# The last batch's output projection split by pairs of heads: three pairs in the last six periods, the fourth behind the last attention

### What does this kernel compute?

```python
xg = xf.reshape(b, NUM_GROUPS, c // NUM_GROUPS, s)
mean, var = xg.mean(axis=(2, 3)), xg.var(axis=(2, 3))
xn = ((xg - mean) * rsqrt(var + EPS)).reshape(b, c, s) * norm_g + norm_b
qkv = einsum('oc,bcs->bos', qkv_w, xn) + qkv_b
q, k, v = split(qkv, 3, axis=1)                       # 8 heads of 64
w = softmax(einsum('bhct,bhcs->bhts', q * scale, k * scale))
a = einsum('bhts,bhcs->bhct', w, v).reshape(b, c, s)
h = einsum('oc,bcs->bos', proj_w, a) + proj_b
return xf + h
```

### What does the change do?

A projection part of the last batch is computed in two pieces. The first ("t", nine matmuls: the three pairs of heads 0 to 2) runs as the dense chunk of the last six periods for parts 0 to 5, and between the periods and the last attention for parts 6 and 7. ScalarE drains it with scale and bias into `part_sums`, which lies in the room of `xn`, and GpSimd adds the residual there. The second ("l", three matmuls: the fourth pair) runs behind the last attention. Its sum onto `part_sums` is made by VectorE straight from PSUM for six parts, and by ScalarE and GpSimd for parts 1 and 3; each part is stored from its own place. The reciprocal of the last row sums moves into the last period.

```diff
--- before.py
+++ after.py
...
+PARTIAL = 6
+LAST_SCALED = [1, 3]
...
+    def partial_chunk(j):
+
+        return (j, "t", 0, j - PERIODS + PARTIAL)
+
     def signals_of(first, last):
 
         kept = [d for d in DENSE if not (first and d[1] == "p") and not (last and d[2] == 4)]
+        if last:
+            kept += [partial_chunk(j) for j in range(PERIODS - PARTIAL, PERIODS)]
...
-        if (b == 0 and chunk[1] == "p") or (b == B - 1 and chunk[2] == 4):
+        if b == B - 1 and j >= PERIODS - PARTIAL:
+            return partial_chunk(j)
+        if b == 0 and chunk[1] == "p":
...
+        xn_end = xn[:].rearrange("p a b c -> p (a b c)").bitcast(F32)
+        part_sums = xn_end.rearrange("p (n s) -> p n s", s=HALF)
...
+        def last_drained(part):
+
+            return (last_scaled, LAST_SCALED.index(part) + 1) if part in LAST_SCALED \
+                else (last_sum[0], last_number(part))
+
+        def last_number(part):
+            return len([n for n in range(part + 1) if n not in LAST_SCALED])
...
+                elif kind == "t":
+                    o, n0 = proj_place(part)
+                    if part == 0:
+                        pe.wait_ge(att_lo, HB * b + 5)
+                    if part == CT:
+                        pe.wait_ge(att_lo, HB * b + 6)
+                        pe.wait_ge(att_moved, 32 * b + 32)
+                    for c in range(CT - 1):
+                        last = split_product(bank, lambda i: w_proj[:, i, c, o * P:(o + 1) * P],
+                                             lambda i: att[:, i, c, n0:n0 + HALF], c, CT - 1)
+                elif kind == "l":
+
+                    o, n0 = proj_place(part)
+                    if part % CT == 0:
+                        pe.wait_ge(att_lo, HB * B - 1 + part // CT)
+                    last = split_product(bank, lambda i: w_proj[:, i, CT - 1, o * P:(o + 1) * P],
+                                         lambda i: att[:, i, CT - 1, n0:n0 + HALF], 0, 1)
...
+            for part in range(PARTIAL, N_PROJ):
+                dense_chunk(B - 1, (0, "t", 0, part), last_proj_bank(part))
             pe.wait_ge(pT_lo, 4 * PERIODS * B)
             pe.wait_ge(att_scaled, HB * B - 1)
             for s in range(ST):
                 attend(HB * B - 1, s, s == ST - 1)
             for part in range(N_PROJ):
+
+                if part in (2, 3):
+                    pe.wait_ge(part_biased, part + 5)
                 if part >= 4:
-                    pe.wait_ge(proj_biased, N_PROJ * (B - 1) + part - 3)
-                dense_chunk(B, (0, "p", 0, part), last_proj_bank(part))
+                    pe.wait_ge(*last_drained(part - 4))
+                dense_chunk(B, (0, "l", 0, part), last_proj_bank(part))
...
+                if kind == "t":
+                    o, _ = proj_place(part)
+                    nc.scalar.activation(part_sums[:, part, :], bank[:, :], ACT.Identity,
+                                         bias=out_bias[:, o:o + 1], scale=QKV_SCALE).then_inc(part_biased, 1)
...
-            for part in range(N_PROJ):
-                drain_dense(B, base + part + 1, (0, "p", 0, part), last_proj_bank(part))
+            for part in range(PARTIAL, N_PROJ):
+                drain_dense(B - 1, base + part - PARTIAL + 1, (0, "t", 0, part), last_proj_bank(part))
+            base += N_PROJ - PARTIAL
+            for n, part in enumerate(LAST_SCALED):
+                act.wait_ge(dense_done, base + part + 1)
+                act.wait_ge(out_free[n], 16 + 64 * (B - 1))
+                nc.scalar.activation(out_sb[:, n, :], last_proj_bank(part), ACT.Copy, scale=QKV_SCALE)\
+                    .then_inc(last_scaled, 1)
...
+                if final and j == PERIODS - 1:
+                    invert_sums(HB * B - 1)
...
-            invert_sums(HB * B - 1)
             att_split_hi(HB * B - 2)
             scale_att(HB * B - 1)
             att_split_hi(HB * B - 1)
+            base = dense_count(B - 1, *signals_of(False, True)[-1][1:]) + N_PROJ - PARTIAL
+            for part in [n for n in range(N_PROJ) if n not in LAST_SCALED]:
+                dve.wait_ge(dense_done, base + part + 1)
+                dve.wait_ge(part_ready, part + 1)
+                nc.vector.scalar_tensor_tensor(part_sums[:, part, :], last_proj_bank(part), QKV_SCALE,
+                                               part_sums[:, part, :], ALU.mult, ALU.add).then_inc(last_sum[0], 1)
...
+            def add_to_partial(part):
+
+                pool.wait_ge(res_loaded[part % 2], 64 * (B - 1) + 16 * (part // 2) + 16)
+                pool.wait_ge(part_biased, part + 1)
+                nc.gpsimd.tensor_tensor(part_sums[:, part, :], part_sums[:, part, :], resid[:, part % 2, :], ALU.add)\
+                    .then_inc(part_ready, 1)
...
+            for part in range(PARTIAL, N_PROJ):
+                add_to_partial(part)
             att_split_lo(HB * B - 1)
-            for part in range(N_PROJ):
-                add_residual(B, part)
+            for n, part in enumerate(LAST_SCALED):
+                pool.wait_ge(last_scaled, n + 1)
+                pool.wait_ge(part_ready, part + 1)
+                nc.gpsimd.tensor_tensor(part_sums[:, part, :], part_sums[:, part, :], out_sb[:, n, :], ALU.add)\
+                    .then_inc(last_sum[1], 1)
...
+            def load_last_residual(part):
+                o, n0 = proj_place(part)
+                if part < 2:
+
+                    sp.wait_ge(out_ready, N_PROJ * (B - 1))
+                else:
+                    sp.wait_ge(part_ready, part - 1)
...
+            load_last_residual(PARTIAL)
             rows_from_dram(HB * B - 1)
-            for part in range(2):
-                load_residual(B, part)
+            load_last_residual(PARTIAL + 1)
             for part in range(N_PROJ):
-                store(B, part)
-                if part + 2 < N_PROJ:
-                    load_residual(B, part + 2)
-
+                o, n0 = proj_place(part)
+                if part in LAST_SCALED:
+                    sp.wait_ge(last_sum[1], LAST_SCALED.index(part) + 1)
+                else:
+                    sp.wait_ge(last_sum[0], last_number(part))
+                sp.dma_start(row(out, B - 1)[o * P:(o + 1) * P, n0:n0 + HALF], part_sums[:, part, :])\
+                    .then_inc(last_out, 16)
+
+            sp.wait_ge(last_out, 16 * N_PROJ)
```

More of the change, by code:

```diff
@@ L222, in attention_block @@
         pT_lo = sem("pT_lo")
+        part_biased = sem("part_biased")
+        part_ready = sem("part_ready")
+        last_scaled = sem("last_scaled")
+        last_sum = [sem("last_sum0"), sem("last_sum1")]
+        last_out = sem("last_out")
         recip_clear = sem("recip_clear")
@@ L268, in drained @@
                 return proj_biased, N_PROJ * b - N_PROJ + part + 1
+            if kind == "t":
+                return part_biased, part + 1
             if kind == "g":
@@ L493, in drain_dense @@
                         .then_inc(proj_biased, 1)
+                    return
+                if kind == "t":
+                    o, _ = proj_place(part)
+                    nc.scalar.activation(part_sums[:, part, :], bank[:, :], ACT.Identity,
+                                         bias=out_bias[:, o:o + 1], scale=QKV_SCALE).then_inc(part_biased, 1)
                     return
@@ L730, in period @@
                 chunk = chunk_at(b, j - 1)
-                if chunk and chunk[1] != "p":
+                if chunk and chunk[1] not in "pt":
                     qkv_split_hi(b if j else b - 1, chunk)
@@ L849, in period @@
                 before, chunk = chunk_at(b, j - 1), chunk_at(b, j)
-                if before and before[1] != "p":
+                if before and before[1] not in "pt":
                     qkv_split_lo(b if j else b - 1, before)
@@ L853, in period @@
                     add_residual(b, chunk[3])
+                if chunk and chunk[1] == "t":
+                    add_to_partial(chunk[3])
                 if j % 4 == 1 and J >= 8:
@@ L931, in load_residual @@
                 sp.dma_start(resid[:, part % 2, :], row(x, b - 1)[o * P:(o + 1) * P, n0:n0 + HALF])\
+                    .then_inc(res_loaded[part % 2], 16)
+            def load_last_residual(part):
[4 more added lines that the diff above has]
+                    sp.wait_ge(part_ready, part - 1)
+                sp.dma_start(resid[:, part % 2, :], row(x, B - 1)[o * P:(o + 1) * P, n0:n0 + HALF])\
                     .then_inc(res_loaded[part % 2], 16)
@@ L977, in period @@
                         store(at_batch, chunk[3])
-                    ahead = DENSE[j + 1] if j + 1 < PERIODS else None
-                    if t % 2 and ahead and ahead[1] == "p" and not first:
+                    ahead = chunk_at(b, j + 1) if j + 1 < PERIODS else None
+                    if t % 2 and ahead and ahead[1] == "p":
                         load_residual(b, ahead[3])
+                    if t % 2 and ahead and ahead[1] == "t":
+                        load_last_residual(ahead[3])
```

(11 more changed lines are left out.)

### What does the profiler show before the change?

One profiled execution on the slowest core, in us unless ns is written; L12 is line 12 of the kernel. 1 busy time (PEld: TensorE's weight loads), 2 busy tenths in 40 slices (PEclk: granted clock), 3 DMA queues, 4 the chain that ended last, 5 costly groups with the idle time before them and its releaser, 6 DMA issues.

```text
span 3464.0 us, 93557 instructions
## 1 busy us (share of the span) xinstructions
PE 3413.0 (99%) x39536; PEld 1970.2 (57%) x39536; DVE 2951.4 (85%) x4427; ACT 2656.4 (77%) x4745; POOL 928.3 (27%) x794
## 2 busy tenths in 40 slices
PE   6999999999999999999999999999999999999998
PEld 3655556555555555555555555555655556555554
DVE  8888888888888888888888888888888888888885
ACT  5787877878778787777877778787787877878775
POOL 3222322323223232222323223232232322323222
PEclk9999999999999999999999999999999999999999
DMA  3122221222312223121222212222122221222112
GB/s 119 35 57 74 69 84 37 81 72 66 88 38 80 66 66 90 49 82 50 71 87 60 82 43 81 72 65 87 35 78 75 68 84 38 84 68 65 54 35 83
DMA packets 218658, 235.20 MB, mean 68 GB/s; under 512 B 27776, under 2 KB 153728, under 8 KB 218240
## 3 DMA queue, kind: packets, MB, share of 16 engines
q1 hardware_dynamic: 218240, 229.22, 22.9%
HBM read 136.33 MB, written 34.08 MB: 49 GB/s over the span
## 4 chain that ended last, share of the span: by engine, by line
PE 97%; DVE 2%; ACT 0%; DMA 0%; POOL 0%; issue 0%; POOLq 0%; SPq 0%; DVEq 0%; ACTq 0%
PE turned L295 39%; PE scores L359 22%; PE att_acc L368 21%; PE turned L380 14%; DVE pT L650 1%; DVE neg_max L642 1%; PE scores L295 0%; ACT pT L533 0%; DMA out<-out_sb 0%; POOL xn L822 0%; DVE stats L606 0%; DMA resid<-x 0%; POOL out_sb L836 0%; DMA pT<-x 0%; PE scores L306 0%
## 5 line engine op out<-in xcount | busy, mean ns | idle before, releaser
L642 DVE TENSOR_REDUCE neg_max<-scores 128x1 f32<-128x1024 f32 x1024 | 1251.3, 1222 | 458.2 <-PE scores L359 449.6
L533 ACT ACTIVATE pT<-turned 128x512 f16<-128x512 f32 x2048 | 1111.4, 595 | 482.8 <-PE turned L380 478.2
L650 DVE TENSOR_TENSOR pT<-turned,pT 128x512 f16<-128x512 f32 x2048 | 1308.6, 680 | 4.3 <-ACT pT L533 4.2
L522 ACT ACTIVATE probs<-scores,neg_max 128x1024 f32<-128x1024 f32 x1024 | 1144.2, 1117 | 9.3 <-DVE neg_max L642 7.3
L359 PE MATMUL scores<-k_nat,q_nat 64*128 64x512 f16 x3072 | 839.2, 380 | 3.3 <-ACT probs L522 2.5
L359 PE MATMUL scores<-k_swap,q_swap 64*128 64x512 f16 x3072 | 839.1, 380 | 0.1
L380 PEld LDWEIGHTS turned<-ident,probs 64*128 64x128 f32 x16384 | 670.5, 139 | 225.8 <-DVE pT L650 26.0
L368 PE MATMUL att_acc<-pT,v_sb 128*64 128x512 f16 x6144 | 765.8, 384 | 3.0 <-DVE att L661 2.5
L295 PE MATMUL turned<-xn,w_qkv 128*128 128x512 f16 x3048 | 702.0, 380 | 0.0
L380 PE MATMUL turned<-ident,probs 64*128 64x64 f32 x16384 | 675.0, 222 | 18.7 <-DVE pT L650 18.7
L295 PEld LDWEIGHTS turned<-xn,w_qkv 128*128 128x128 f16 x3048 | 277.7, 98 | 317.3
(11 more groups left out here) (75 smaller groups left out, 1615.8 us busy)
## 6 DMA issues: line engine op xcount, KB each, us to landing
x_in<-x SPq DMA_DIRECT2D x240, 256.0 KB, 3.3
q_swap<-q_nat SPq DMA_DIRECT2D x256, 128.0 KB, 2.3
recip_rows<-recip_dram SPq DMA_DIRECT2D x256, 128.0 KB, 3.1
resid<-x SPq DMA_DIRECT2D x128, 256.0 KB, 3.7
out<-out_sb SPq DMA_DIRECT2D x128, 256.0 KB, 2.1
k_swap<-k_nat SPq DMA_DIRECT2D x128, 128.0 KB, 2.3
recip_dram<-recip_turned SPq DMA_DIRECT2D x512, 1.0 KB
att<-att_spare SPq DMA_DIRECT2D x32, 256.0 KB, 3.3
```

Source lines behind the costliest of these rows:

```text
L522: nc.scalar.activation(probs[:, t % 2, :], scores[:, t % 2, :], ACT.Exp, bias=neg_max[:, t % 4:t % 4 + 1], accum_out=row_sum[:, t // 8 % 2 ...
L533: nc.scalar.activation(pT[:, half % 2, 0, :, tile, q0:q0 + HD], turned_bank(J, bank).rearrange("p (s q) -> p s q", q=HD), ACT.Copy)\
L642: nc.vector.tensor_reduce(neg_max[:, t % 4:t % 4 + 1], scores[:, t % 2, :], AX.X, ALU.max, negate=True).then_inc(max_ready, 1)
L650: nc.vector.tensor_tensor(part[1], turned_bank(J, bank).rearrange("p (s q) -> p s q", q=HD), part[0], ALU.subtract).then_inc(pT_lo, 1)
```

### How long did it take before?

| | before |
|---|---|
| median of 3 runs | 3465.1 us (3462.86 to 3465.75) |
| the profiled execution's own time | 3465.75 us |
| its span | 3464.0 us |
| PE busy | 3413.0 us (99%) |
| DVE busy | 2951.4 us (85%) |
| ACT busy | 2656.4 us (77%) |
| POOL busy | 928.3 us (27%) |
| chain that ended last | PE 97%, DVE 2% |

### Faster or slower?

The kernel needs nearly the same time, 0.3% less.

| | before | after |
|---|---|---|
| median, runs side by side | 3463.4 us (3462.86 to 3465.98, 7 runs) | 3453.3 us (3452.71 to 3456.15, 7 runs) |
| ratio to before | | 0.997, 95% interval 0.9960 to 0.9979 |
| the profiled execution's own time | 3465.75 us | 3453.3 us |
| its span | 3464.0 us | 3451.6 us |
| PE busy | 3413.0 us | 3407.8 us |

The kernel is 10.1 us faster, 0.3%. The profiled execution of before lies 2.3 us above the median of before here, so the difference of the two spans, 12.4 us, is larger than that of the medians.

A forecast was written before the change was run, and what follows sets the result against it. TensorE bounds periods with twelve matmuls, VectorE the last six, and everything behind them is exposed. From 3465.1 us, +3.5 ahead and -15.5 behind the last attention gave 3453, put down as 3453.5 us, range 3450 to 3459.

The forecast's parts named there:

- Fuller periods: Last six periods: nine matmuls need 5.96 us on TensorE, so the six take 35 us, 4 more than before.
- Two products ahead of the attention: Between the periods and last attention: two products add 3.9 us but cover the wait of 1.9, so +2 us.
- The attention: Last attention: TensorE kept busy up to it gives the full clock, 48 matmuls in about 5.3 us, -2.7 us.
- Behind the attention: After the last attention: last sum near 6.3 us, last store near 11, so 26.5 us become 11, -15.5 us.
- The way in which it could have ended not faster: Nine-matmul periods stretch to 7.5 us, stores queue to 16: 3465 us; overall chances 0.09 within 0.2%, 0.04 slower.
- The term for the clock: Last attention: 8.01 us at a mean granted clock of 0.66 becomes about 5.3 at full clock, -2.7 us.

### Why was the prediction right?

The forecast was 3453.5 us, the measurement 3453.3. The kernel before read 3465.1 us in the three runs that the forecast stood on and 3463.4 in the seven beside the new kernel, so the measured gain is 10.1 us where 11.6 were forecast. That the two times agree to 0.2 us is in part luck. The terms of the sum came to -12 us, which gives 3453.1, put down as 3453.5; the stretches of the two profiles came to -12.6. And the profile that the terms were read from belongs to an execution of 3465.75 us, not to one of 3465.1. The two misses are of one size and cancel.

The main cause of the outcome: behind the last attention the program has nothing to overlap with, and that stretch shrank from 26.5 to 10.3 us, for 3.7 us more ahead of it. Two limits stood in that stretch one over the other, 20.8 us of TensorE's products and a chain of output buffers, each held until its store has landed, of about the same size (19.6 us in a kernel that has the residuals added already), and the change lowered both at once. With the new sums and stores alone, all products still behind the attention, the kernel took 3462.9 us, because TensorE's 20.8 us still bound (23.95 us for the stretch). With the products moved alone, the sums made the old way, it took 3464.3 us, because the buffer chain then bound (19.6 us) and the fuller periods were still paid for. The kernel before took 3464.1 us beside them. Neither half shows a gain in the medians; their 95% intervals leave room for at most 4.8 and 3.5 us, and together the halves gain ten.

Step by step, from the two profiles:

- Fuller periods. Forecast: TensorE bounds a period of nine matmuls at 5.96 us, and the six take 35 us, 4 more (35 - 30.6 is 4.4; the sum took it as 4). Measured: 34.90 us, 4.3 more. A period began every 5.97 us, and the chain of waits through these periods is all TensorE's, where before 73% of it was VectorE's. With the early products taken out of the periods and put in one piece ahead of the attention, the periods fell back to 30.60 us and the kernel took 3461.2 us, 7.9 more: the room in the periods bounded by VectorE is what makes these products cheap, 4.3 us for 11.7 us of matmuls.
- Two products ahead of the attention. Forecast +2 us, since they cover a wait. Measured 4.00 in place of a wait of 1.89, +2.1.
- The attention. Forecast 5.3 us in place of 8.01 with TensorE kept busy up to it. Measured 5.30, at a granted clock of 1.00, where the wait and the attention together had a mean of 0.66.
- Behind the attention. Forecast: the last sum at 6.3 us, the end at 11. Measured 6.1 and 10.25. The stretch was 0.75 us over-sized, the largest miss of a term: 0.25 us in the sums and 0.5 in the stores, whose median time to landing was 2.4 us and the longest 3.0. Of the 4.2 us from the last sum to the end 1.4 pass before the last store is issued: the queue stands until GpSimd has added its second part, and the store of that part and the four behind it then follow one another. The forecast spoke only of crowding, and its 2.1 us for one store alone is the median of all 128 stores of the kernel before, most of them not alone.
- The way in which it could have ended not faster, periods of 7.5 us and stores that queue to 16 us, did not occur.

One thing the forecast left unsaid. It counted the matmuls that leave the stretch and went on with sums that run overlapped, but it did not say that the move pays nothing without the new sums. Its number was right because the change brought both; had the diff moved the products only, a count of matmuls would have promised most of the gain, and the measured change would have been none.

The term for the clock, 2.7 us, was right for the profile that it was read from, but not every execution of the kernel before has that loss. Six of 28 have a mean granted clock of 1.000 over the whole program, which leaves no room for the 3.4 us of missing clock of the profiled one, and they took 3462.5 to 3463.6 us. An estimate for the profiled one without the loss, 3465.75 - 2.7 = 3463.1 us, lies among them. So the gain is about 12.5 us over an execution like the profiled one and about 10 over one without the loss; this is the likely reason why the medians gave 10.1 where 11.6 were forecast, and it is argued from these clocks and not tested by a run.

What lowers the clock is only bounded by the runs. The granted clock has two levels here, 1.00 (2.4 GHz) and 0.50 (1.2 GHz). In the kernel before, the last six periods kept TensorE busy for 24.8 of 30.6 us, the clock fell behind them, about half a microsecond into the wait of 1.9 us, and the first 5.5 us of the attention ran at a mean of 0.51. With the new sums alone and equally sparse periods it fell earlier, inside the last period, ahead of the wait, and the attention took 6.65 us. With equally sparse periods and the early products right behind them it did not fall, and the attention took 5.30. With full periods (34.8 of 34.9 us busy) and a wait of 1.25 us it did not fall either: 5.33. So in these single profiles the fall stands only with the sparse periods, and not in every execution that has them; that the short wait has no part in it is not shown. Why it falls in some executions and not in others stays open. The Trainium skill, "TensorE: Matmul & The Clock Gate", in its part on the clock gate, says that the monitor behind the gate sets one of these two levels, by how busy the engine has been recently; the 0.50 and 1.00 of these stretches agree.

### What carries over to other kernels?

Where work behind the last overlapped stage is to be shortened, count every chain in that stretch, not only the engine that the profile shows busy: a ring of two output buffers whose total time comes near the products' is hidden behind them, and becomes the bound as soon as they leave. The cheapest place for products that are ready early is a stage that another engine bounds; read its price from the room there (here 4.3 us were paid for 11.7), and not from the length of the products. Test the two halves of such a change apart, since each of them alone can measure as nothing. And take the time before from many executions, not from the profiled one: here its slow clock behind the last period, which other executions did not have, made up 2.7 us of the 12.6 that the profiles promised.

### What did the runs show of the hardware?

- The granted clock fell to 0.50 at the end of or behind six periods in which TensorE was busy for 81% of the time (24.8 of 30.6 us), in a gap of 1.3 us in one profile and of 1.9 us in another; in a third with such periods it did not fall. In one profile it stayed at 1.00 through a gap of 1.25 us behind periods in which TensorE was busy for 34.8 of 34.9 us. The same kernel can have such a fall in one execution and not in the next.
- One store of 256 KB lands 2.0 us after its issue when stores come in pairs with room between them, as all eight did in the run with the old sums. Eight issued within 5.65 us land in 2.0 to 3.0 us, median 2.4, so that crowding them costs up to 1.0 us each; the stretch behind the attention moved 205 GB/s at a DMA share of 0.55.
- Scaling and adding 128 x 512 float32 values takes 0.66 to 0.69 us on VectorE with one operand in PSUM; the addition alone takes 1.25 us on GpSimd with both in SBUF.
